# Second attention, filter and mixing fused into one staggered stage, and three ring banks with one score bank in the first attention

### What does this kernel compute?

```python
x = x + L0_xattn(layernorm(x), ctx, mask)     # 8 heads of 64, softmax over 64 keys
x = x + L0_ffn(layernorm(x))                  # int16/int4 grids, four passes
x = x + L1_xattn(layernorm(x), ctx)           # below
x = x + L1_ffn(layernorm(x))                  # 8 experts, only the first 256 tokens

# L1_xattn, on x_text = layernorm(x):
scores = Q @ K.T / sqrt(32)                   # 4 heads, 64 x 64 per batch
topv, topi = top_k(scores, 32)                # softmax over the 32 largest
attn_mean = attn.mean(heads); c_t = attn_mean @ V
x = layernorm(x_text, g_in, b_in) * (1 + gate * scale_in) + gate * shift_in
y = s4d(x)                                    # 64 x 64 causal filter per channel
y = y * (1 + gate * scale_out) + gate * shift_out
xt = x_text + y
xt = xt + gelu(layernorm(xt, g_ffn, b_ffn) @ W1 + b1) @ W2 + b2
return layernorm(xt, g_out, b_out)
```

### What does the change do?

In `attention0` the ring has three banks in place of two, and the scores have one bank in place of two. The feed-forward passes and `experts` are the same.

`attention1`, `filter_tokens` and `mix` become one stage, `second_attention`. It has 45 steps x, from -3 to 44. In step x each engine works on half x of the attention (0 to 31) and, at fixed distances behind, on older quads: quad q gets its outgoing FiLM on PE at x = 2q+7, is filtered, scaled and summed on DVE at 2q+8, turned and put through the hidden layer at 2q+9, multiplied back at 2q+10, summed at 2q+11, and normed and stored at 2q+12. The filter works on chunks of two quads, in two pieces at steps 4c+6 and 4c+7, each of 128 matmuls with 8 columns; all filter matrices are loaded once (`tb`, 16 DMAs) and stay. `u_t` is gone: the attended context stays in SBUF. PSUM: three banks `ring` (front, turned, hidden, filter, emptied by ACT in the order `rnum`), three banks `dring` (FiLM in, FiLM out, back, read by DVE in the order `dnum`), one for scores, one shared by mean and attended context.

Other edits in it: the loops are written out; what the top-k rounds removed is marked with -2^127, and one activation of 512 columns (`selection`) turns that into 0 or 1, with which POOL multiplies (`selected`), so that the second row of 8 exponentials goes; the first normalisation moves from DVE to ACT (`normed_x`) and is kept for the mixing, which no longer repeats it; adding b2 moves from DVE to POOL (`residual`); DVE's small memsets after each wait go.

```diff
-        ring = [m.ps(f"ring{i}") for i in range(2)]
-        sp_ = [m.ps(f"s{i}") for i in range(2)]
+        ring = [m.ps(f"ring{i}") for i in range(3)]
+        sp_ = m.ps("s")
...
-                wait(pe, ring_evac, n - 1)
+                wait(pe, ring_evac, n - 2)
...
-                wait(pe, s_taken, n - 1)
+                wait(pe, s_taken, n)
...
+FILM_OUT, FILTERED, TURNED, BACK, SECOND, LAST = 7, 8, 9, 10, 11, 12
...
+            def slot(*use):
+                n = rnum(*use)
+                wait(pe, r_used, n - RB + 1)
+                return ring[n % RB]
+
+            def dslot(*use):
+                n = dnum(*use)
+                wait(pe, d_used, n - DB + 1)
+                return dring[n % DB]
...
+            def filter_tokens(c, i):
+                if (c, i) == (0, 0):
+                    pe.wait_ge(v.t_in, 16 * 2 * (D // v.CHANNELS))
+                pe.wait_ge(d_used, dnum("in", 2 * CHUNK * (c + 1) - 1) + 1)
+                same, other = slot("filter", c, i, 0), slot("filter", c, i, 1)
...
+                for k in range(D // 4):
+                    for half, to in enumerate((same, other)):
+                        ch = half * D // 2 + i * D // 4 + k
+                        for b in range(2):
+                            r = slice(b * SEQ, b * SEQ + SEQ)
+                            w = slice((b ^ half) * SEQ, (b ^ half) * SEQ + SEQ)
+                            last = pe.matmul(to[w, k * n:k * n + n], v.tb[r, ch, :], xc[r, tiles, ch],
+                                             start=True, stop=True)
+                last.then_inc(r_ready, 2)
...
+            def body(x):
+                film_in(x - 2)
...
+                    film_out(q)
...
+                    back(q)
...
+                    turn(turning)
+                front(x + 2)
+                scores(x + 1)
+                mean(x - 1)
+                if turning is not None:
+                    hidden(turning)
+                attend(x - 1)
+                if piece:
+                    filter_tokens(*piece)
...
+            def body(x):
+                selection(x - 1)
...
+                    normed_x(q)
...
+                    keep_turned(turning)
...
+                    last_norm(q)
+                front(x + 2)
+                exps(x)
+                take(x + 1)
+                keep_mean(x - 1)
+                if turning is not None:
+                    gelus(turning)
+                keep_attended(x - 1)
+                if piece:
+                    filtered(*piece)
...
+                    norm(q)
...
+            def out_scale(q):
+                dve.wait_ge(r_used, rnum("filter", q // CHUNK, 1, 1) + 1)
...
+            def between(x, i):
+
+                out, back, ahead = quad_at(x, FILTERED), quad_at(x, SECOND), quad_at(x, -3)
+                if i == 0:
+                    if out is not None:
+                        out_scale(out)
+                    if back is not None:
+                        second(back)
+                if i == 1:
+                    if out is not None:
+                        out_shift(out)
+                    if back is not None:
+                        last_stats_of(back)
+                if i == 2:
+                    if back is not None:
+                        last_means(back)
+                    total_of(x - 1)
+                if i == 3:
+                    inverse(x - 1)
+                    if out is not None:
+                        first(out)
...
+                if i == 5:
...
+                    in_scale(x - 2)
+                if i == 6:
+                    in_shift(x - 2)
```

More of the change, by code:

```diff
@@ new lines, in turn, with hidden @@
+            def turn(q):
+                pe.wait_ge(n_ready, q + 1)
+                to = slot("turned", q)
+                for t in range(QT):
+                    last = pe.transpose(to[:, t * P:t * P + P], nq[:, q % 2, t, :], g.ident[:, :])
+                last.then_inc(r_ready, 1)
+            def hidden(q):
+                pe.wait_ge(r_used, rnum("turned", q) + 1)
+                for c in range(4):
+                    to = slot("hidden", q, c)
+                    pe.matmul(to[:, :], g.w1[:, c * P:c * P + P], nt[:, :], start=True, stop=True).then_inc(r_ready, 1)
@@ new lines, in gelus, with last_norm @@
+            def gelus(q):
+                for c in range(4):
+                    src = kept("hidden", q, c)
+                    if q >= 1:
+                        act.wait_ge(d_ready, dnum("back", q - 1) + 1)
+                    act.activation(hid[:, c, :], src[:, :], ACT.Gelu, bias=g.b1[:, c:c + 1]).then_inc(r_used, 1)
+            def last_norm(q):
+                u = q % 2
+                act.wait_ge(last_rstd, q + 1)
+                t = total[:, u, :, :]
+                apply(t, [total[:, u, k, :] for k in range(QT)], mv2[:, u, :, 1:2], nbl[:, u, :, :]).then_inc(last_ready, 1)
@@ new lines, in second, with last_stats_of @@
+            def second(q):
+                n = dnum("back", q)
+                dve.wait_ge(d_ready, n + 1)
+                dve.wait_ge(resid_ready, q + 1)
+                wait(dve, x_ready, q - 1)
+                dve.tensor_tensor(total[:, q % 2, :, :], dring[n % DB][:, :].rearrange("p (t d) -> p t d", d=D),
+                                  xq[:, q % 2, :, :], ALU.add).then_inc(d_used, 1)
+            def last_stats_of(q):
+                dve.wait_ge(d_used, dnum("back", q) + 1)
+                for t in range(QT):
+                    last = dve.bn_stats(stats2[:, q % 2, t, :], total[:, q % 2, t, :])
+                st.done(last)
+                at["last", q] = st.n
@@ L2221, in program @@
             g.v = Mixer(nc, second)
-            run(ATTENTION1 + [experts])
-        if stages and mix not in stages and experts not in stages:
+            run(SECOND_ATTENTION + [experts])
+        if stages and second_attention not in stages and experts not in stages:
             dump(nc, a, g, out)
```

1071 lines of the change are left out of this document (499 added, 572 removed).

### What did one profiled run look like?

One profiled execution on the slowest core, in us unless ns is written; L12 is line 12 of the kernel. 1 busy time (PEld: TensorE's weight loads), 2 busy tenths in 40 slices (PEclk: granted clock), 3 DMA queues, 4 the chain that ended last, 5 costly groups with the idle time before them and its releaser, 6 DMA issues. The chain is left out here.

```text
span 1536.1 us, 28083 instructions
## 1 busy us (share of the span) xinstructions
PE 1173.2 (76%) x8831; PEld 773.0 (50%) x8831; DVE 1083.3 (71%) x5258; ACT 809.9 (53%) x1675; POOL 447.1 (29%) x625
## 2 busy tenths in 40 slices
PE   1878999999996496667767777777777745799964
PEld 0455666666665342222754445454555535466643
DVE  2388665666668597979539999999999930455635
ACT  1455555555552158968434555545555424477751
POOL 0122232222322100000024434444344310176770
PEclk9999999999998598879886766767667557699997
DMA  7000000000000620000000000000000304011100
GB/s 195 20 13 25 14 26 14 24 16 14 26 14 1 83 27 0 0 0 0 0 11 1 22 12 17 16 11 21 11 18 15 81 23 75 25 39 47 46 28 11
DMA packets 69978, 40.09 MB, mean 26 GB/s; under 512 B 38667, under 2 KB 62677, under 8 KB 69845
## 3 DMA queue, kind: packets, MB, share of 16 engines
q1 hardware_dynamic: 68276, 35.32, 10.1%
q10 hardware_dynamic: 1568, 3.18, 0.6%
HBM read 26.73 MB, written 11.76 MB: 25 GB/s over the span
## 5 line engine op out<-in xcount | busy, mean ns | idle before, releaser
L1654 DVE MATCH_REPLACE8 at_rest<-at_m,at_rest 128x64 f32<-128x64 f32 x768 | 150.3, 208 | 0.0
L834 DVE TENSOR_TENSOR at_sd<-at_s,at_mk 128x512 f32<-128x512 f32 x64 | 44.2, 690 | 135.9 <-PE at_s L684 135.6
L783 POOL TENSOR_TENSOR at_pr<-at_sd,at_sm 128x512 f32<-128x512 f32 x64 | 67.0, 1048 | 191.2 <-DVE at_sm L845 191.2
L1366 PE MATMUL at_ring<-at_ht,g_m 128*96 128x512 f32 x128 | 105.7, 978 | 10.9 <-ACT at_ht L1438 10.9
L1652 DVE MAX8 at_m<-at_rest 128x8 f32<-128x64 f32 x768 | 106.2, 210 | 0.9
L1415 PE MATMUL at_f<-g_film,at_ut 97*128 97x256 f32 x128 | 63.7, 651 | 47.3 <-ACT at_ut L1477 47.3
L1380 PEld LDWEIGHTS at_s<-at_ctxt,at_qm 98*128 98x128 f32 x512 | 77.4, 233 | 33.4 <-issue 26.8
L1546 POOL TENSOR_TENSOR at_df<-at_so,at_rest 128x512 f32<-128x512 f32 x32 | 40.5, 1266 | 182.1 <-ACT at_rest L1459 182.1
L752 ACT COPY at_pts<-at_pt 128x512 f32<-128x512 f32 x64 | 37.5, 586 | 103.9 <-PE at_pt L692 103.8
L1380 PE MATMUL at_s<-at_ctxt,at_qm 98*128 98x64 f32 x512 | 76.7, 315 | 12.9 <-ACT at_ctxt L1440 11.5
L684 PEld LDWEIGHTS at_s<-at_kt,at_qt 64*64 64x64 f32 x2048 | 66.2, 137 | 37.3 <-ACT at_kt L666 11.8
(11 more groups left out here) (304 smaller groups left out, 3068.5 us busy)
## 6 DMA issues: line engine op xcount, KB each, us to landing
at_ctxn<-in_ctx SPq DMA_DIRECT2D x32, 192.0 KB, 2.5
at_mk<-mask_rows SPq DMA_DIRECT2D x16, 256.0 KB, 3.7
skewed_taps<-g_taps_sb SPq DMA_DIRECT2D x1, 4096.0 KB, 32.2
mix_tb<-skewed_taps SPq DMA_DIRECT2D x16, 256.0 KB, 4.7
out<-g_x SPq DMA_DIRECT2D x16, 256.0 KB, 2.5
u_t<-at_ut ACTq DMA_DIRECT2D x16, 194.0 KB
mx_ut<-u_t SPq DMA_DIRECT2D x16, 194.0 KB
g_x<-in_x SPq DMA_DIRECT2D x2, 512.0 KB, 6.0
```

What stands on the lines that cost most here:

```text
L783: pool.tensor_tensor(pr[:, t % 2, :, :], sd[:, n % DEEP, :, :], sm[:, n % DEEP, :].unsqueeze(2).to_broadcast([P, 8, SEQ]), ALU.mult).then_ ...
L1366: last = pe.matmul(slot[0:C, :], g.m1[:, k - 1, :], ht[:, x.u, :], start=True, stop=True)
L1654: last = dve.match_replace(rest[:, x.par, k, :], m8[:, x.par, k, r, :], src[:, x.par, k, :], -3.0e38)
```

### What were the times without the change?

| | us |
|---|---|
| median of 3 timed runs | 1540.03 |
| the profiled execution, device time | 1537.85 |
| its span | 1536.1 |
| busy in the span: PE / DVE / ACT / POOL | 1173.2 / 1083.3 / 809.9 / 447.1 |

### Did it help?

The edit saved 3.7% of the run time.

The changed kernel takes **1480.97 us** (median of four runs, 1477.66 to 1486.08) against 1539.49 for the kernel before in the same session: ratio 0.9625, interval 0.9584 to 0.9666. The forecast was 1442. The profiled execution is the slowest of the four: 1486.08 with a span of 1484.2, where the sum of the prediction had 1438.

What follows compares the result with a forecast made beforehand. DVE was taken to bound the fused stage, PE nearly level: start 775, head 22, first steps 102, wait 6, six cycles 421, tail 77, experts 35 give 1438 of span, hence 1442 us; range 1370 to 1505.

Steps and rivals of the forecast that it cites:

- `attention0`, 12 off: First attention: 12 us shorter through its bank changes, range 25 off to 5 on.
- The ring: First attention: three ring banks instead of two speed up the ring's 192 matmuls, saving 19 us at most.
- the score bank: First attention: one score bank instead of two is free, since DVE waits for PE; up to 44 us if DVE were late.
- The new DVE step, 15.0: Fused stage: a full DVE step, attention half plus mixing, takes 15.0 us, of which mixing is 2.6.
- A piece, 5.0 us: Filter on PE in the fused stage: each of 16 pieces, 256 records of 8 columns, takes 5.0 us.
- Rival C: Filter keeps its own rows' pace, 57 ns a record at both clocks: piece 14.5 us, total 1575; chance 0.07.
- The two waits of a cycle: Fused stage: DVE waits 5 us for POOL's product and some 5 net for ACT's piece copy, lengthening four steps by 10.2.
- PE "nearly level, so the order decides": Fused stage: per two steps PE has 28.4 us of DVE's 30, so the order decides where DVE waits.
- Tail, 77: End of the fused stage from step 32: 39 us to the last piece's emptying, then 38, together 77.
- Rival A: Fused stage: the filter's wait is hidden and DVE bounds, four steps take 60 us, total 1370; chance 0.17.
- B: Filter: a record costs 36 ns, 4.2 us more for each of 14 pieces on the path, total 1501; chance 0.14.
- D: Fused stage: ACT's queue ends every step 2.5 us late, 24 steps cost 60 us and the tail 15: 1517; chance 0.07.

Runs made afterwards that it cites:

- the later stages: Changed kernel with each quad's way back, from FiLM-out to the last half, starting two steps later, with seven `hq` buffers: 1481.61 us, ratio 0.9618.

### Why was the prediction right, and where it was not?

The direction was right, and 1481 lies in the range, 39 above the 1442. By its own steps:

- **`attention0`, 12 off**: 12.6, but as the sum of two terms of which one was put at nothing. The ring gave 18.2, where 19 was put as the most; the score bank, "free", cost 5.6.
- **Head, 22**: 20.9 (774.5 to 795.37).
- **The new DVE step, 15.0**: 14.3 where nothing waits. Right.
- **A piece, 5.0 us**: 5.6. The nearest row (22 ns a record, four quarters taking turns) gives just that, 256 x 22 ns, and in part by luck: the row was taken at clock 1.00, while here 22 is the average of 16 ns at the upper clock and 29 at the lower. Rival C, 57 ns a record, is out. The 25 ns of the Trainium skill (TensorE: Matmul & The Clock Gate, "Wait — 56ns, not 53.3ns?"), counted by record, do not hold here at the upper clock: 132 records in 2.15 us, 16 ns each. Counted by matmul, with two records to each, it is 33 ns, and they do. The 0.6 us over 16 pieces are 10 of the 39, and the gaps inside the pieces, which the price left out, are 9.5 more.
- **The two waits of a cycle**: both are where they were foretold, but longer: 8.2 us a cycle on L1905 (41.0 in five) and 7.8 on L1871 (38.9), where 5 and 5 made up the 10.2. That was the kind of profile to expect, and yet not the cause: taking the first away altogether, or shortening the second by 48 us in sum, moved the total by 4 us at most.
- **PE "nearly level, so the order decides"** is the step that failed. PE was put at 28.4 us for two steps, 56.8 for four, with no idle time and at a clock of 0.9. It is busy 321.45 us in five cycles, 64.3 each, at 0.81, and idle some 10 more in gaps of up to 3.1 us, between matmuls that need another engine's step and inside the pieces. That is the 74.7. The chain of DVE's waits, on which the sum was built, does not set it: with the way back, the piece or the copies moved, the cycle was 72.3 to 75.6. PE's own order does matter where it covers a wait: moving `back` cost 25 us. Six cycles at 74.2 instead of 70.2 are 24 us of the 46 that the span is over the sum. The largest part of this that the runs size is the pieces, 1.2 us each over the 5.0 with their gaps, about 19 us over the 16; what the lower clock adds beyond that is at most 5 to 10 us, and no larger than the noise.
- **Up to the first filtered quad**: the forecast had 905, measured 914.8, because DVE already waits 9.84 us for POOL's product in step 7.
- **Tail, 77**: 88.7 (1360.1 to 1448.8), with 21.6 us at the last piece's copy and 24.7 in four waits for `back`. A tail well over 80 was one of the prediction's own signs of being wrong. **Experts, 35**: 35.4.

Rival A (DVE bounds once the wait is hidden, 1370) fell with the later stages: the wait on L1905 was hidden, and the cycle was 72.3 and not 60. B and C priced a record at 36 and 57 ns, over the 22 measured. D asked for an ACT that is late in each step; ACT waits 93.9 us for the pieces instead.

### What carries over to other kernels?

When stages are fused and several engines come out nearly level, sum each engine's own queue with its idle gaps and at the clock that it will get, not only the waits of the engine with the most work: a wait that stands in the profile may be no more than the place where a fuller queue shows. Test that by moving the wait; if the sum of waits stays and only their names change, look for the engine whose own gaps are short and seldom end with those others. Before moving an instruction out of a wait, ask what it covers where it stands. And batch small matmuls along their columns before rearranging them.

### What did the runs show of the hardware?

Matmuls with 64 by 64 weights over the four quarters take 5.6 us for 256 records with 8 columns and 5.5 with 16. A run of them has gaps of about 0.9 us, 9.5 us in all, that the profile puts down to no other engine ("issue"); the DMA queue `instruction` has 31 packets in the cycles with them and 12 or 13 without. Behind the piece at 1180 the clock was at its lower level with PE busy 5.00 of 5 us; with 256 columns a matmul the clock over the cycles was 0.89 or 0.90. Interleaved by twelves with score and mean matmuls, at a clock of 0.78 against 0.81, both kinds slow down (scores from 275 to 307 ns, means from 295 to 356, a piece from 5.6 to 7.5 us).
